# Dense attention tiles turned by VectorE and transfers, one transposed output, one ring

### Which function is being tuned?

```python
logits = f1 + f2
w = jnp.where(logits >= 0, logits, 0.2 * logits)
masked = jnp.einsum('bhik,bkj->bhij', w, adj)          # 512x512x512 per head and graph
attn = softmax(where(masked != 0, masked, -inf), axis=3)
out = jnp.einsum('bhij,bhjd->bhid', attn, support)
x = layernorm(x + tanh(out + bias + inputs @ proj_w.T + proj_b))
...
v, q, k = relu(x @ W.T + b)                             # 128 wide
h = jnp.clip(jnp.einsum('bih,bjh->bij', q, k) * adj, 0.0, CLAMP_HI) - NEG_PENALTY * (1.0 - adj)
x = layernorm(x + softmax(h, axis=2) @ v)
```

### What was edited?

In turns 2 to 15 the four dense tiles are turned by VectorE's block transposes into `turned_dense` and by 16 transfers into `probT[H]`, not by TensorE's flips. The four dense outputs `o0` to `o3` (slots 5 to 8) become one transposed output `ot` at slot 10 (v as weights, the probabilities as the moving operand), a copy by ScalarE into `headsT_sb`, and four transposes `of` at slot 13. The statistics of the second norm go to slot 5 of the turn after, the write of the output to slot 10 of it; x1 gets two buffers. `prob` becomes the same ring as `neg_h`, so that the mask of a tile waits until the tile four before it is turned. `scrap` goes (the row sums write adjacency onto itself), and `head_scale` shares `recip`. The jobs `sp0`, `sp1` move from slots 9, 11 to 8, 9, and places in PSUM are dealt out anew. Head 1's logits of graph 1 are made in slots 18 and 19 of turn 0, not in slot 3 of turn 1, and two of the second turn's copies go from slot 4 to slot 3.

```diff
+EARLY_LOGITS = {18: (0, 1), 19: (2, 3)}
-STATS2 = {6: ("o0", (0,)), 7: ("o1", (1,)), 8: ("o3", (2, 3))}
+LATE_STATS2, END_LATE_STATS2 = 5, 3
-WRITE_OUT = 16
+LATE_OUT, END_LATE_OUT, WRITE_OUT = 10, 4, 16
-NEXT_JOBS = {3: "f2", 9: "sp0", 11: "sp1", 12: "f1"}
-DENSE_JOBS = {5: "o0", 6: "o1", 7: "o2", 8: "o3"}
+NEXT_JOBS = {3: "f2", 8: "sp0", 9: "sp1", 12: "f1"}
+DENSE_JOBS = {10: "ot", 13: "of"}
-SECOND_COPIES = {4: (-3, -2, -1)}
+SECOND_COPIES = {3: (-3, -2), 4: (-1,)}
-PLACES = {"sp0": "flip0", "sp1": "flip1", "x1t": "flip0", "q": "flip1", "k": "flip0"}
+PLACES = {"sp1": "flip0", "ot": "flip1", "f1": "flip0", "x1t": "flip1", "q": "flip0", "k": "flip1"}
...
     def is_moved(self, s):
+        if s < NB:
+            return self.dense_moved and s >= 0
         return FIRST_MOVED <= s < FIRST_MOVED + NB * len(self.moved)
...
-        prob = [sb(f"prob{i}", [P, N]) for i in range(RING)]
+        prob = neg_h
...
+            def move_dense(t):
+
+                sp.wait_ge(s_blocks, t.block_no(NB - 1) + 1)
+                if due(t.dense_moves):
+                    sp.wait_ge(s_side, t.before.side["ot"] + 1)
+                sp.nop(nofuse=True)
+                for k, a in itertools.product(range(QS), range(QS)):
+                    c = (a + k) % QS
+                    sp.dma_start(probT[H][c * Q:(c + 1) * Q, a, :].rearrange("r (j x) -> r j x", j=NB),
+                                 turned_dense[a * Q:(a + 1) * Q, c, :, :]).then_inc(s_moved_dense, 16)
...
                     sp.dma_start(f_dram[q].rearrange("b e c -> (b e) c"), f_rows[:]).then_inc(s_f2_stored, 16)
+                    if t.dense_moved:
+                        move_dense(t)
                     sp.wait_ge(s_f2_stored, (g + 1) * 16)
...
+                if name == "ot":
+                    pe.wait_ge(s_moved_dense, moves(t.dense_moves + 1))
+                    pe.wait_ge(s_v, t.g - 1)
+                elif name == "of":
+                    pe.wait_ge(*read(t, "ot"))
...
+                elif name == "ot":
+                    for b in range(NB):
+                        probs = probT[H][:, :, b * P:(b + 1) * P].rearrange("p a (i q) -> p i a q", i=NB)
+                        mm = nc.tensor.matmul(into[:], v_sb[:, b, :], probs, start=(b == 0), stop=(b == NB - 1))
+                elif name == "of":
+                    for b in range(NB):
+                        mm = nc.tensor.transpose(into[:, b * P:(b + 1) * P], headsT_sb[:, b * P:(b + 1) * P], ident[:])
...
+                elif name == "ot":
+                    act.wait_ge(s_heads, t.g)
+                    op = nc.scalar.copy(headsT_sb[:], into[:])
...
-                last = s - RING if t.dense or not NB <= s < 2 * NB else s - NB - RING
-                if t.is_moved(last):
-                    act.wait_ge(s_blocks, t.block_no(last) + 1)
-                elif due(n - RING + 1):
-                    act.wait_ge(s_flip, t.flip_no(last) + 1)
...
-                if due(n - RING + 1):
-                    dve.wait_ge(s_exp, n - RING + 1)
+                wait_for_ring(t, s)
                 dve.wait_ge(s_pen, m + 1)
...
+                    if g == SECOND - 1 and s in EARLY_LOGITS:
+                        for b in EARLY_LOGITS[s]:
+                            logits(t, g + 1, q, 1, b)
-                    if s == NEXT_HEAD and t.heads:
+                    if s == NEXT_HEAD and t.heads and g != SECOND:
                         for unit, b in LOGITS[s]:
                             logits(t, g, t.p, unit, b)
```

More of the change, by code:

```diff
@@ L113, in __init__ @@
         self.next = g < GRAPHS - 1
+        self.dense_moved = self.dense and g < GRAPHS
+        self.dense_moves = before.dense_moves + bool(before.dense_moved) if before else 0
+        self.dense_flips = NB * (self.dense and not self.dense_moved)
+        self.late_out = 3 <= g <= GRAPHS
+        self.own_out = g >= GRAPHS
         jobs = {}
@@ L134, in __init__ @@
         self.moved_turns = before.moved_turns + bool(before.moved) if before else 0
-        self.flip_base = before.flip_base + NB * before.dense + (H * before.heads - len(before.moved)) * NB if before else 0
+        self.flip_base = before.flip_base + before.dense_flips + (H * before.heads - len(before.moved)) * NB if before else 0
+        self.block_base = before.block_base + NB * (before.dense_moved + len(before.moved)) if before else 0
     def has_tile(self, s):
@@ L160, in flip_no @@
             return self.flip_base + s
-        return self.flip_base + NB * self.dense + s - NB - (NB * len(self.moved) if s >= FIRST_MOVED else 0)
+        return self.flip_base + self.dense_flips + s - NB - (NB * len(self.moved) if s >= FIRST_MOVED else 0)
     def block_no(self, s):
-        return self.moved_turns * len(MOVED) * NB + s - FIRST_MOVED
+        return self.block_base + (s if s < NB else NB * self.dense_moved + s - FIRST_MOVED)
     def tile(self, s):
@@ L252, in build @@
         pairT = sb("pairT", [P, QS, NB, len(PAIR), P])
+        turned_dense = sb("turned_dense", [P, QS, NB, P])
         turned_0 = probT[H - 1][:].rearrange("p c (j x) -> p c j x", j=NB)
-        scrap = sb("scrap", [P, N], BF16)
         headsT_sb = sb("headsT_sb", [P, N])
         recip = sb("recip", [P, NB, H])
-        head_scale = sb("head_scale", [P, NB, H])
+        head_scale = recip
         stats = sb("stats", [P, NB, 6])
@@ L263, in build @@
         rstd = sb("rstd", [P, NB])
-        x1 = sb("x1", [P, NB, P])
+        x1 = [sb(f"x1_{i}", [P, NB, P]) for i in range(2)]
         x1T = sb("x1T", [P, N])
@@ L298, in build @@
         s_moved_0 = sem("head0_blocks_moved")
+        s_moved_dense = sem("dense_blocks_moved")
         s_moved_pair = sem("heads_1_and_2_blocks_moved")
@@ L447, in _ @@
                     load_f2(t, 1)
+                if t.dense_moved and not t.next:
+                    move_dense(t)
                 if t.heads:
@@ L465, in _ @@
                     move_pair(t)
-                if t.dense:
-                    sp.wait_ge(s_out, g - 1)
+                for graph in [g - 3] * t.late_out + [g - 2] * t.own_out:
+                    sp.wait_ge(s_out, graph + 1)
                     sp.nop(nofuse=True)
-                    sp.dma_start(rows(out, g - 2), out_sb[:]).then_inc(s_stored, 16)
+                    sp.dma_start(rows(out, graph), out_sb[:]).then_inc(s_stored, 16)
             sp.wait_ge(s_stored, 16 * GRAPHS)
@@ L553, in side_job @@
                     pe.wait_ge(s_x1, t.g)
-                if name[0] == "o":
+                if name == "ot":
[3 more added lines that the diff above has]
+                    pe.wait_ge(*read(t, "ot"))
+                elif name[0] == "o":
                     pe.wait_ge(s_probT, t.flip_no(DENSE + int(name[1])) + 1)
@@ L566, in side_job @@
                 elif place[:4] == "flip":
-                    pe.wait_ge(s_probT, t.flip_base + NB * t.dense - (1 if place == "flip0" and t.heads else 0))
+                    pe.wait_ge(s_probT, t.flip_base + t.dense_flips - (1 if place == "flip0" and t.heads else 0))
                 if name == "f2":
@@ L580, in side_job @@
                     for b in range(NB):
-                        mm = nc.tensor.transpose(into[:, b * P:(b + 1) * P], x1[:, b, :], ident[:])
+                        mm = nc.tensor.transpose(into[:, b * P:(b + 1) * P], x1[1 - t.p][:, b, :], ident[:])
+                elif name == "ot":
[5 more added lines that the diff above has]
+                        mm = nc.tensor.transpose(into[:, b * P:(b + 1) * P], headsT_sb[:, b * P:(b + 1) * P], ident[:])
                 elif name in ("q", "k"):
@@ L682, in copy_flipped @@
                     if t.group(s) == H and t.before.dense:
-                        act.wait_ge(s_side, t.before.side["o3"] + 1)
+                        act.wait_ge(s_side, t.before.side["ot" if t.before.dense_moved else "o3"] + 1)
                     if t.group(s) < H and s >= 0 and due(t.g):
@@ L734, in _ @@
                         relu_v(t)
-                    if s == WRITE_OUT and t.dense:
+                    if s == (END_LATE_OUT if t.own_out else LATE_OUT) and t.late_out:
+                        write_out(g - 3)
+                    if s == WRITE_OUT and t.own_out:
                         write_out(g - 2)
@@ L745, in _ @@
                                 act.wait_ge(s_rowsum, 1)
-                            nc.scalar.activation(scrap[:], adj_sb[q][:, b, :], ACT.Identity,
+                            nc.scalar.activation(adj_sb[q][:, b, :], adj_sb[q][:, b, :], ACT.Identity,
                                                  accum_out=rowsum[:, b:b + 1]).then_inc(s_rowsum, 1)
@@ L763, in _ @@
                             act.wait_ge(s_heads, g - 1)
+                        if t.before.dense_moved:
+                            act.wait_ge(s_side, t.before.side["of"] + 1)
                         nc.scalar.copy(headsT_sb[:], headsT[:]).then_inc(s_headsT, 1)
@@ L769, in _, with wait_for_ring @@
         def _(dve):
+            def wait_for_ring(t, s):
```

(62 more changed lines are left out.)

2 lines of the change are left out of this document (1 added, 1 removed).

### What did one profiled run look like?

One profiled execution on the slowest core, in us unless ns is written; L12 is line 12 of the kernel. 1 busy time (PEld: TensorE's weight loads), 2 busy tenths in 40 slices (PEclk: granted clock), 3 DMA queues, 4 the chain that ended last, 5 costly groups with the idle time before them and its releaser, 6 DMA issues. The chain is left out here.

```text
span 852.6 us, 15018 instructions
## 1 busy us (share of the span) xinstructions
PE 820.5 (96%) x4408; PEld 613.7 (72%) x4408; DVE 664.8 (78%) x1622; ACT 641.6 (75%) x1384; POOL 571.6 (67%) x450
## 2 busy tenths in 40 slices
PE   5989999999999999999999999999999999999975
PEld 3876677687776868777776877768687776868743
DVE  4665969699696969969697896969789696987654
ACT  5875786878778696877869788786978869696644
POOL 3885868676786867678686767859676785957110
PEclk9999999999999999999999999999999999999988
DMA  5231553635355573545657354564726557450000
GB/s 154 47 89 37 132 128 96 169 92 132 107 120 146 92 178 89 121 116 110 157 100 172 78 136 114 104 154 106 171 68 135 116 105 167 89 126 13 13 1 25
DMA packets 84849, 91.77 MB, mean 108 GB/s; under 512 B 9888, under 2 KB 60192, under 8 KB 84768
## 3 DMA queue, kind: packets, MB, share of 16 engines
q1 hardware_dynamic: 84336, 90.22, 45.4%
q10 hardware_dynamic: 432, 0.59, 0.2%
HBM read 41.55 MB, written 5.18 MB: 55 GB/s over the span
## 5 line engine op out<-in xcount | busy, mean ns | idle before, releaser
L489 PE MATMUL score<-adj_r,w_hi 128*128 128x512 f32 x1024 | 310.3, 425 | 0.1
L1004 POOL TENSOR_TENSOR w_lo<-w,w_hi 128x1024 fp32r<-128x1024 f32 x126 | 301.9, 2396 | 10.3
L489 PE MATMUL score<-adj_r,w_lo 128*128 128x512 f32 x1024 | 277.1, 392 | 0.7 <-DVE w_lo L830 0.7
L675 ACT ACTIVATE prob<-neg_h,neg_max 128x512 f32<-128x512 f32 x256 | 184.0, 719 | 117.5 <-DVE neg_max L786 117.2
L776 DVE TENSOR_SCALAR zero_pen<-score 128x512 bf16<-128x512 f32 x256 | 175.8, 687 | 78.1 <-PE score L489 77.6
L489 PEld LDWEIGHTS score<-adj_r,w_lo 128*128 128x128 f32 x1024 | 192.7, 188 | 45.0 <-DVE w_lo L830 1.6
L489 PEld LDWEIGHTS score<-adj_r,w_hi 128*128 128x128 f32 x1024 | 182.1, 189 | 47.8 <-issue 17.7
L997 POOL CAST w_hi<-w 128x1024 fp32r<-128x1024 f32 x126 | 130.9, 1039 | 120.8 <-PE score L489 63.0
L711 ACT ACTIVATE w<-f_all,f,row_scale 128x512 f32<-128x512 f32 x252 | 198.5, 807 | 0.0
L786 DVE CUSTOM_DVE_ANT_0 neg_h<-score,zero_pen 128x512 f32<-128x512 f32 x256 | 170.4, 666 | 11.5 <-DVE zero_pen L776 0.2
L514 PEld LDWEIGHTS flip<-ident,prob 128*128 128x128 f32 x608 | 75.2, 141 | 49.0 <-issue 31.8
(11 more groups left out here) (106 smaller groups left out, 893.0 us busy)
## 6 DMA issues: line engine op xcount, KB each, us to landing
pairT<-turned SPq DMA_DIRECT2D x224, 128.0 KB, 2.4
adj_sb<-in_adj SPq DMA_DIRECT2D x15, 1024.0 KB, 5.9
f_all<-f_rows_dram SPq DMA_DIRECT2D x60, 256.0 KB, 8.3
probT<-probT SPq DMA_DIRECT2D x224, 64.0 KB, 3.4
xT_sb<-in_xT SPq DMA_DIRECT2D x16, 256.0 KB, 9.1
x_sb<-in_x SPq DMA_DIRECT2D x16, 256.0 KB, 2.9
out<-out_sb SPq DMA_DIRECT2D x16, 256.0 KB, 2.8
f_rows_dram<-f_rows SPq DMA_DIRECT2D x15, 64.0 KB, 5.5
```

The costliest lines, as they stand in the source:

```text
L489: mm = nc.tensor.matmul(score[s % RING][:], part[:, b, i * P:(i + 1) * P], adj_r[t.p][:, b, :], start=(part is w_hi[k] and b == 0), stop=( ...
L675: op = nc.scalar.activation(prob[s % RING][:], neg_h[s % RING][:], ACT.Exp, scale=-1.0, bias=neg_max[t.p][:, i, h:h + 1], accum_out=sums[t ...
L1004: nc.gpsimd.tensor_tensor(w_lo[h % 2][:, part, :], w[h % 2][:, part, :], w_hi[h % 2][:, part, :].bitcast(F32), ALU.subtract).then_inc(s_lo, 1)
```

### How fast was the old version?

| | before |
|---|---|
| median of 3 runs | 857.58 us |
| profiled execution, its own time | 854.37 us |
| its span in the profile | 852.6 us |
| TensorE busy, matmuls | 820.5 us (96%) |
| VectorE busy | 664.8 us (78%) |
| ScalarE busy | 641.6 us (75%) |
| GpSimd busy | 571.6 us (67%) |
| moved by DMA | 91.77 MB |

### What was predicted before the run?

The prediction took TensorE, with hardly a gap between turns, to set the end, so time is the sum of what it issues: 857.6 - 20 (turns) - 4 (turn 1) + 4 (new waits) = 837 us, range 829 to 849.

### Faster or slower?

Change in run time: +2.4%.

The changed kernel takes 876.51 us (median of five runs, 873.83 to 882.20), the kernel before beside it 856.35 us. The ratio is 1.0244 (95% interval 1.0216 to 1.0273): slower, where 837 us were forecast.

The account below looks back on a forecast made before the run.

Parts of the forecast that it names:

- TensorE saves 1.4 us a turn: TensorE, turns 2 to 15: dropped flips and dense outputs outweigh the transposed output, 1.4 us a turn, 20 us in all.
- Turn 1 gains 4 us: Turn 1: most of TensorE's 3.5 us stand for a ScalarE copy goes, with some of what follows, 4 us.
- New waits cost 0.3 us a turn: TensorE's new waits, with head values two flips earlier and VectorE gaining four block transposes: 0.3 us a turn, 4 us.
- VectorE, it was said, is full late in a turn already: Late in a turn: VectorE is busy 12.89 of 13 us already, though TensorE was not held there.
- The strongest way to the other side: VectorE, some 2.6 us more a turn, holds up scores; TensorE stands 2 to 3 us; 865 us; slower by over 0.5%: 0.08.
- The merged ring: Merging two rings makes a mask wait for the flip four tiles back, done while VectorE looks for zeros; no size given.

### Why was the prediction wrong?

The forecast was 837 us, faster with a chance of 0.87; the kernel went from 856 to 877 us. Point by point:

- TensorE saves 1.4 us a turn in fourteen turns, 20 us. This held. Its busy time fell from 820.5 to 802.5 us, 18.0 us, and in a turn from 49.85 to 48.6 us; the measured turns without their waits took 48.7 us against a mean of 50.04 us. The transposed output itself saved nothing: with the flips given back and the transposed output kept, TensorE was busy 50.1 to 50.2 us a turn, against 49.85 before.
- Turn 1 gains 4 us. It held: the wait of 3.5 us for a ScalarE copy is gone, and the first dense score of turn 2 came at 99.91 us, not at 103.41.
- New waits cost 0.3 us a turn, 4 us. This step failed. Three waits of TensorE (for the pair, that is the moved blocks of heads 1 and 2, for ScalarE's copy of the heads, and for the third flip of a turn) took 47.9 us in all in the profiled execution, 44.1 us of them in 13 turns, 3.4 us a turn.
- VectorE, it was said, is full late in a turn already, but TensorE was not held there. The reading was right and the inference from it, that so little would come of more work there, wrong. That TensorE did not stand in those slots said nothing of when VectorE ended: its last block transposes of heads 1 and 2 start a move of some 12.5 us (16 issues in 10.05 us, 2.4 us to landing), and the head values of the next turn need its end. Before, the pair's last transfer was issued at 460.9 us, landed some 2.4 us later, and was used at 464.3 us: about 1 us of slack in a turn of 49.9, less than the 1.4 us that TensorE was to save in one.
- The strongest way to the other side, 865 us through VectorE's 2.6 us more a turn, named the right engine and, in the main, the wrong reason. With the four dense tiles given back to TensorE's flips, so that neither the added transposes nor the added transfers were there, and all else as changed, the kernel still took 871.9 us, with 1.5 us a turn more on TensorE; and with all of VectorE's work kept and 1.29 us a turn of it moved to a later slot it took 865.4 us, 11 us less.

The main cause of the slower time is that the change makes VectorE end the blocks of heads 1 and 2 later against TensorE, by 1.78 us a turn: their transfers were issued 2.54 us ahead of the first dense score before and 0.76 us ahead after, to within 0.07 us in 13 turns of each kernel. Three things come together there, all between slot 10 and slot 17. The transposed output is one lump of 3 us on TensorE, in which VectorE stands 3.20 us without a tile; behind it VectorE is never idle up to the last block, so that what stands there counts in full: the reading of the dense output, 1.29 us, comes to slot 13; and `row_zero`, which needs 0.17 us, now begins near the start of a GpSimd operation and takes 2.15 us where it took 1.20. What each of the three is worth alone was not separated, and no run took the lump apart. What shows that VectorE's lateness sets the time: with the two row operations moved out of slot 12 into the time that VectorE stands at slot 10 (and, for them, one of ScalarE's row sums from slot 10 to slot 7), the kernel took 855.8 us, all of the loss back, and `row_zero` 0.17 us. With nothing moved but the reading of the dense output, to behind the pair's last block transpose, it took 865.4 us. The second of these leaves VectorE's total work as it was. The lead of the transfers followed the work that was moved: it grew from 0.76 to 3.12 us with the 2.3 us of the row operations moved, to 2.08 us with the 1.29 us of the reading moved, and stayed at 0.76 us with the four dense transposes gone. The merged ring, which all these kernels keep, is not the main cause either, since one of them reaches 843.3 us with it.

The other two waits follow from the same lateness, as far as the traces show. The next graph's adjacency is queued behind the pair's transfers (issued 8.24 us into the turn before, 10.01 after), ScalarE stands for it at its row sums, and its copy of the heads comes behind them; the third flip started at 415.45 us, right behind a copy by ScalarE (414.78 to 415.34) that comes after the last exponential of a turn (414.06), whose mask VectorE makes late. With the row operations moved these two shrank from 29.0 to 2.0 us in all.

A second cause lies behind the first, and the prediction had no term for it: the dense transfers fill SyncE's queue (16 issues, 10 to 11 us a turn). With the row operations moved, a quarter of these transfers gave 843.3 us where all of them gave 855.8: with VectorE on time the pair's transfers meet a broadcast that left the queue late, and land 3.9 us after issue in the median, up to 7.3, not 2.4. With VectorE late, as in the changed kernel, the same cut gave only 6 us. The queues of five kernels (before, changed, and the three with the row operations moved) agree on this. In 39 of their 70 turns the pair's first transfer is issued at least 5.27 us behind the last broadcast, and the pair's median landing is 2.3 to 2.5 us; in 23 it is issued at most 3.53 us behind it, and the landing is 3.8 to 6.8 us. The second holds for one turn of 14 in the kernel before and for one in the changed one, and for eight with the row operations alone moved. Whether the transfers' own share of the DMA engines costs anything beside that was not separated. Part of the price is the clock. Over the 13 turns the two kernels differ by 15.0 us, 655.4 against 640.4, and 5.0 us of that is TensorE's busy time (634.2 against 629.3): with all transfers it ran at half clock behind three of its waits for the pair and was busy 49.8, 49.9 and 51.1 us in those turns, where the other ten have 48.3 us in the mean.

843.3 us, measured with a kernel that leaves out three quarters of the dense blocks, lies in the range that was forecast. TensorE's saving is there (busy 48.3 to 48.6 us in the turns that reach 48.9 us), and waits of 10.9 us in 13 turns, against the 4 us forecast, are most of what it lies above 837.

### What carries over to other kernels?

An engine that shows no idle time says nothing of how near the others are to holding it up: before pricing what it saves, follow the longest loop through the other engines and the transfers, from a product on it back to the same product a turn later, and compare that length with the turn. Here the loop had about 1 us to spare and the saving was some 1.3 us. Work for a second engine is priced by where in that loop it stands: 1.3 us a turn of VectorE's work, moved from slot 13 to slot 19, behind the last block transpose of the pair, were worth 11 us, and 2.3 us a turn moved into a time in which it stood anyway were worth 21.

### What did the runs show of the hardware?

`row_zero`, an operation of VectorE on 4 elements a row from SBUF to SBUF, took 1.20 us (median) before, 2.15 us after and 0.17 us at slot 10, where GpSimd stands too. Its end is the end of GpSimd's operation beside it; these are the two operations in the kernel before (ends 442.48 and 442.45 us), and GpSimd's in the kernel after, against 448.50 + 2.15 = 450.65 us:

```profile
441.27 1.21 DVE L954 TENSOR_SCALAR row_zero<-rowsum 128x4 f32<-128x4 f32 x1
440.06 2.39 POOL L1004 TENSOR_TENSOR w_lo<-w,w_hi 128x1024 fp32r<-128x1024 f32 x1
...
448.23 2.40 POOL L1069 TENSOR_TENSOR w_lo<-w,w_hi 128x1024 fp32r<-128x1024 f32 x1
```

The Trainium skill, "SBUF — State Buffer", section "SBUF: two separate sides", says that VectorE in a two-port mode and GpSimd take one port pair by turns, each for a whole instruction. The trace agrees, with `row_zero` ending 0.02 to 0.03 us after GpSimd's operation each time, and shows that four elements a row are enough to be held up; which mode `row_zero` ran in the trace does not say.

In the kernel with the early row operations TensorE stood 3.35 us in one turn and then ran the head values at half its clock. Windows of 5 us in and 2.7 us behind these head values, and then windows in those of three other turns, behind waits of 2.00, 2.62 and 3.28 us (the last columns are granted clock, DMA share, GB/s):

```profile
513.40:518.40 5.00, 5.00 (x24) 1.26 (x28) 0.38 (x4) 1.70 (x5) 4.83 (x4) 0.50 0.88 254
519.90:522.60 2.70, 2.70 (x15) 2.26 (x13) 0.62 (x2) 1.41 (x4) 0.21 (x2) 1.00 0.41 99
...
213.00:215.00 2.00, 2.00 (x12) 0.54 (x8) 0.00 (x0) 1.07 (x5) 1.93 (x2) 0.50 0.58 174
362.20:364.20 2.00, 1.96 (x12) 0.75 (x16) 1.21 (x10) 1.51 (x4) 2.00 (x1) 0.53 1.04 397
616.60:618.60 2.00, 2.00 (x20) 0.78 (x24) 0.51 (x5) 0.81 (x3) 2.00 (x2) 1.00 0.88 270
```

A granted clock of 0.50 is 1.2 GHz, and 1.00 is 2.4. The head values behind the wait of 3.35 us took 6.5 us from their start to the next work, where they take 3.6 us at full clock, so this wait put TensorE 6.3 us behind; the whole turn took 5.5 us more than the shortest ones (54.42 against 48.91 us). The length of the wait alone does not tell whether the clock falls: it was low behind waits of 2.00 and 2.62 us too, and full behind one of 3.28 us.
